# Attention scores from fp32r pairs in 32-row quadrants instead of bf16 triples stacked through memory

**Profile.** How to read it: one execution, slowest core, us unless ns; L and a number is a source line. 1 busy time by engine, 2 the same in 40 slices (tenths; PEclk the granted TensorE clock), 3 DMA queues, 4 the chain that set the end, 5 groups by cost and what they waited for, 6 DMA issues and landing times.

```text
span 532.6 us, 6690 instructions
## 1 busy us (share of the span) xinstructions
PE 446.6 (84%) x2331; PEld 260.1 (49%) x2331; DVE 374.1 (70%) x652; ACT 301.4 (57%) x543; POOL 133.8 (25%) x121
## 2 busy tenths in 40 slices
PE   6408100599999999999999989999999899999993
PEld 4303000122232323233234867887877776888883
DVE  3509300788888888888743989777897984868756
ACT  1502000177777777777799758887778676242220
POOL 9526200300000009100001954444433443000000
PEclk8858755599999999999999999999999999999998
DMA  4471221000000000000002300200000000000000
GB/s 158 114 197 62 91 78 81 12 1 2 1 1 2 1 1 2 1 1 2 2 2 61 98 0 2 79 1 1 1 1 1 1 0 2 1 0 2 1 20 20
DMA packets 9297, 14.67 MB, mean 28 GB/s; under 512 B 2501, under 2 KB 6857, under 8 KB 8977
## 3 DMA queue, kind: packets, MB, share of 16 engines
q1 hardware_dynamic: 9265, 14.26, 8.7%
HBM read 12.07 MB, written 2.10 MB: 27 GB/s over the span
## 4 chain that ended last, share of the span: by engine, by line
PE 66%; DVE 16%; issue 10%; DMA 5%; ACT 2%; SPq 1%; POOL 0%; DVEq 0%; ACTq 0%; POOLq 0%
PE psum L654 11%; PE psum L643 10%; PE psum L614 9%; DVE neg_max L918 6%; PE psum L833 5%; PE psum L733 3%; PE psum L734 3%; PE psum L746 3%; PE psum L735 3%; PE psum L747 3%; PE psum L748 3%; PE psum L818 3%; DMA q_stack<-kept_q 3%; PE psum L820 3%; PE psum L819 3%
## 5 line engine op out<-in xcount | busy, mean ns | idle before, releaser
L918 DVE TENSOR_REDUCE neg_max<-psum 128x1 f32<-128x1024 f32 x128 | 150.0, 1217 | 34.8 <-PE psum L614 34.1
L496 ACT ACTIVATE probs<-psum 128x512 f32<-128x512 f32 x256 | 138.4, 599 | 49.4 <-PE psum L643 48.2
L614 PE MATMUL psum<-k_stack,q_stack 128*128 128x512 bf16 x256 | 79.9, 397 | 24.5 <-DMA q_stack<-kept_q 17.1
L1120 DVE TENSOR_TENSOR hid<-gelu,psum 128x512 f32<-128x512 f32 (+1 forms) x102 | 69.1, 685 | 27.1 <-ACT gelu L522 22.7
L446 POOL TENSOR_TENSOR hid_lo<-hid,hid_hi 128x512 fp32r<-128x512 f32 (+1 forms) x51 | 66.5, 1304 | 82.5 <-ACT hid_hi L506 82.1
L643 PE MATMUL psum<-q_stack,k_stack 128*128 128x512 bf16 x256 | 86.4, 383 | 0.3 <-ACT probs L496 0.3
L506 ACT CAST hid_hi<-hid 128x512 fp32r<-128x512 f32 (+1 forms) x102 | 62.9, 616 | 18.8 <-DVE hid L1120 17.6
L522 ACT ACTIVATE gelu<-psum 128x512 f32<-128x512 f32 (+1 forms) x102 | 61.1, 599 | 16.8 <-PE psum L735 16.1
L654 PE MATMUL psum<-probs,v_strip 128*32 128x512 f32 x512 | 68.2, 605 | 0.2
L643 PEld LDWEIGHTS psum<-q_stack,k_stack 128*128 128x128 bf16 x256 | 20.8, 98 | 69.5 <-ACT probs L496 53.5
L614 PEld LDWEIGHTS psum<-k_stack,q_stack 128*128 128x128 bf16 x256 | 22.5, 99 | 59.4 <-DMA q_stack<-kept_q 17.3
(11 more groups left out here) (147 smaller groups left out, 642.4 us busy)
## 6 DMA issues: line engine op xcount, KB each, us to landing
ctx_rows<-in_ctx SPq DMA_DIRECT2D x5, 640.0 KB, 15.8
k_stack<-kept_k SPq DMA_DIRECT2D x1, 1728.0 KB
q_stack<-kept_q SPq DMA_DIRECT2D x3, 384.0 KB
w_rows<-in_L_ffn_w_weight SPq DMA_DIRECT2D x1, 1024.0 KB, 5.6
q_stack<-kept_q SPq DMA_DIRECT2D x3, 288.0 KB
kept_k<-k_parts SPq DMA_DIRECT2D x3, 256.0 KB, 2.9
kept_q<-q_parts SPq DMA_DIRECT2D x6, 128.0 KB, 5.8
k_stack<-kept_k SPq DMA_DIRECT2D x1, 576.0 KB
```

The source lines that it names most:

```text
L496: nc.scalar.activation(probs[:, n % 2, hh, :], score_bank(i), ACT.Exp, scale=SCALE).then_inc(score_done, 1)
L614: last = mm(slot[:, HALF * n:HALF * (n + 1)], q_stack[:, half, h, P * b:P * (b + 1)], k_stack[:, h, HALF * n:HALF * (n + 1)], start=True, ...
L918: V.tensor_reduce(neg_max[:, u, i:i + 1], slot, axis=AX.X, op=ALU.max, negate=True).then_inc(vec_free, 1)
L1120: V.tensor_tensor(hid[0:rows, k % 3, :], gelu[0:rows, k % 2, :], cross_bank(k)[0:rows, :], ALU.mult).then_inc(xa_hid, 1)
```

**Timings so far.**

| | before |
|---|---|
| time, median of 3 runs (lowest to highest) | 535.74 us (533.64 to 924.61) |
| span of the profiled execution | 532.6 us |
| PE busy | 446.6 us (84%) |
| DVE busy | 374.1 us (70%) |
| ACT busy | 301.4 us (57%) |
| POOL busy | 133.8 us (25%) |
| PE busy from 0 to 60, 60 to 75, 75 to 100 us | 28.95, 0.00, 2.89 us |
| PE busy in 200 us of attention (100 to 300 us) | 196.15 us |
| PE busy from 320 to 440 us (ctx stage) | 116.68 us |

**Reference program.**

```python
def attention(x, qkv_w, qkv_b, proj_w, proj_b):              # H = 16, D = 8
    q, k, v = split_heads(x @ qkv_w + qkv_b)
    attn = softmax(einsum('bnhd,bmhd->bhnm', q, k) * D ** -0.5)
    return einsum('bhnm,bmhd->bnhd', attn, v).reshape(b, n, c) @ proj_w + proj_b

x = layernorm(x + attention(x))
x = layernorm(x + (gelu(x @ ctx.T) * (x @ ctx.T)) @ ctx)
x = layernorm(x + experts(x))    # softmax router, 2 of 4 groups, 2 of 8 experts, silu(gate) * up, then down
```

**Patch.** q and k are held as an fp32r high part and a low part. Each head has a quadrant of 32 partitions: the 8 columns stand three times in it (high by high, low by high, high by low), and two more rows hold the maxima against ones. The host lays the weights out with the columns repeated, so that one f32 projection writes the three copies of four heads in place, and the low copies come from a masked subtraction: the first three of 18 jobs on ScalarE and VectorE, the other 15 on GpSimd, which scales and subtracts. Nothing is written to memory and read back. x, ctx and the experts' weights are also laid out transposed by the host, so that the transposes of them on PE are gone, and GpSimd splits all of ctx and the experts' first weights from SBUF. PE issues halves of maximum tiles and scores of other quadrants in turn. The projection of the first half's attention moves from step 56 to step 38, and the buffers of hid_hi and hid_lo go from four to three.

```diff
-PARTS = 3
-PAIRS = PARTS * D
-MROW = PARTS * PAIRS
-ONES = 0x3F803F80
 GH = 4
 NG = H // GH
-VW = 32
+ROWS = 32
+QK_ROWS = 3 * D
+M_AT = QK_ROWS
+SC_ROWS = QK_ROWS + 2
+VW = D + 1
+OW = 32
 KB = N // P
 UNITS = 2 * NG
 STEPS = UNITS * KB
 MAX_TILES = UNITS * UT
 MAX_STEPS = STEPS - UT // 2
...
+PROJECTED = ([(K_PART, 0, 0), (Q_PART, 0, 0), (K_PART, 0, 1),
+              (K_PART, 1, 0), (K_PART, 1, 1), (Q_PART, 1, 0), (V_PART, 0, 0), (V_PART, 0, 1)]
+             + [(kind, g, h) for g in (2, 3) for kind, h in ((K_PART, 0), (K_PART, 1), (Q_PART, 0))]
+             + [(Q_PART, g, 1) for g in range(NG)])
+FAST = 3
+JOBS = len(PROJECTED)
+STAGE = 9
+BEFORE_MAX = 2
...
-PROJ = (56, 9)
+PROJ = (38, 9)
...
+def score_head(n, i):
+    lead = max_tile_of(min(UT + LEAD + 2 * n, MAX_TILES - 1))[2]
+    return (lead + 1 + i) % GH
+def stacks_for(u):
+    half, g = divmod(u, NG)
+    kinds = [(Q_PART, g, half), (K_PART, g, 0), (K_PART, g, 1)]
+    return max(PROJECTED.index(k) for k in kinds) + 1 - FAST
...
+            for half in range(2):
+                hs = slice(HALF * half, HALF * (half + 1))
+                sp.dma_start(x_T[:, hs], x_T_in[:, hs]).then_inc(x_T_here[half], 16)
+            sp.dma_start(late_w[:, :], late).then_inc(late_here, 16)
+            sp.dma_start(x_rows[:, :, :].rearrange("p t c -> p (t c)"), x_in).then_inc(x_here, 16)
 ...
-                        sp.dma_start(kept_k[part].rearrange("d h t -> h d t"), k_parts[:, part, :]).then_inc(k_kept, 16)
...
-                        sp.dma_start(kept_q[0, part].rearrange("d h t -> h d t"),
...
-                    stack_k(slice(0, GH), 0)
-                    stack_q(0, slice(0, GH), 0)
...
+            for n in range(CTX_LOADS):
+                a, b = PER * P * n, F if n == CTX_LOADS - 1 else PER * P * (n + 1)
+                sp.dma_start(ctx_T[:, a:b], ctx_T_in[:, a:b]).then_inc(ctx_T_here[n], 16)
+            for n in range(CTX_LOADS):
+                a, b = PER * n, PER * (n + 1)
+                sp.dma_start(ctx_rows[:, a:b, :].rearrange("p j c -> p (j c)"),
+                             ctx_in[:, C * a:C * b]).then_inc(ctx_here[n], 16)
+            sp.dma_start(ctx_rest[:, :], ctx_rest_in).then_inc(ctx_rest_here, 16)
             for u in range(UNITS):
                 half, g = divmod(u, NG)
...
+                sp.wait_ge(vec_free, VEC_AT["max rows", u] + 1)
+                for a in range(2):
+                    dst = q_stack[M_AT + a:P:ROWS, g, HALF * half:HALF * (half + 1)]
+                    sp.dma_start(dst.bitcast(f32), m_parts[:, u % 2, a, :].bitcast(f32)).then_inc(m_rows, 16)
             sp.wait_ge(pv_done, STEPS)
-            sp.dma_start(w13_rows_a[:, :, :], w13_view[:, 0:2 * NE, :]).then_inc(experts_here[0], 16)
             sp.wait_ge(o_read, UNITS)
...
-            sp.dma_start(w2_rows[:, :, :], w2.rearrange("e c i -> c e i")).then_inc(experts_here[2], 16)
+            half = NE * INTER
+            for n in range(2):
+                sp.dma_start(w13_T[:, half * n:half * (n + 1)], w13_in[:, half * n:half * (n + 1)]).then_inc(w13_here[n], 16)
+            sp.dma_start(w2_T[:, :], w2_in).then_inc(w2_here, 16)
...
-            first, later = slice(0, GH), slice(GH, H)
-            nc.gpsimd.memset(k_stack[64:P, first, :].bitcast(u32), ONES).then_inc(stack_set, 1)
-            nc.gpsimd.memset(q_stack[64:P, 0, first, :].bitcast(u32), 0).then_inc(stack_set, 1)
-            nc.gpsimd.memset(k_stack[64:P, later, :].bitcast(u32), ONES).then_inc(stack_set, 1)
-            nc.gpsimd.memset(q_stack[64:P, 0, later, :].bitcast(u32), 0).then_inc(stack_set, 1)
-            nc.gpsimd.memset(q_stack[64:P, 1, :, :].bitcast(u32), 0).then_inc(stack_set, 1)
...
+            for s, (kind, g, half) in enumerate(PROJECTED[FAST:]):
+                src = stage[:, s % STAGE, :]
+                pool.wait_ge(staged, s + 1)
+                if kind == V_PART:
+                    last = G.tensor_tensor(v_strip[:, HB * half:HB * (half + 1), :, 0:D],
+                                           src.rearrange("p (b h d) -> p b h d", h=H, d=D),
+                                           bias_v.rearrange("p (h d) -> p h d", d=D).unsqueeze(1).broadcast_to([P, HB, H, D]),
+                                           ALU.add)
+                else:
+                    link(G.tensor_scalar(pool_high[:, :], src, mask(kind), None, ALU.mult))
+                    last = G.tensor_tensor(stack_slice(kind, g, half), src, pool_high[:, :].bitcast(f32), ALU.subtract)
+                last.then_inc(pool_made, 1)
+                pool.wait_ge(pool_made, s + 1)
...
+                a, b = 4 * P * c, min(4 * P * (c + 1), F)
+                pool.wait_ge(ctx_T_here[min(b - 1, FB * P - 1) // (PER * P)], 16)
+                pool.wait_ge(ctx_T_here[min(a, FB * P - 1) // (PER * P)], 16)
+                link(G.tensor_copy(ctx_T_hi[:, a:b], ctx_T[:, a:b]))
+                G.tensor_tensor(ctx_T_lo[:, a:b], ctx_T[:, a:b], ctx_T_hi[:, a:b].bitcast(f32), ALU.subtract).then_inc(ctx_split, 1)
+            for c in range(CTX_CHUNKS):
+                a, b = 4 * c, min(4 * (c + 1), FB)
+                pool.wait_ge(ctx_here[(b - 1) // PER], 16)
+                pool.wait_ge(ctx_here[a // PER], 16)
+                link(G.tensor_copy(ctx_hi[:, a:b, :], ctx_rows[:, a:b, :]))
+                last = G.tensor_tensor(ctx_lo[:, a:b, :], ctx_rows[:, a:b, :], ctx_hi[:, a:b, :].bitcast(f32), ALU.subtract)
+                if b == FB:
+                    link(last)
+                    pool.wait_ge(ctx_rest_here, 16)
+                    link(G.tensor_copy(ctx_hi[0:FR, FB, :], ctx_rest[:, :]))
+                    last = G.tensor_tensor(rest_lo[:, :], ctx_rest[:, :], ctx_hi[0:FR, FB, :].bitcast(f32), ALU.subtract)
+                last.then_inc(rows_split, 1)
             for k in range(XA):
...
+            A.dma_start(early_w[:, :], early).then_inc(early_here, 16)
+            A.dma_start(rest_w[:, :], rest).then_inc(rest_here, 16)
+            sc.wait_ge(early_here, 16)
+            for j, (kind, g, half) in enumerate(PROJECTED):
+                sc.wait_ge(job_ready, j + 1)
+                if j < FAST:
+                    A.activation(fast_high[:, j, :], job_bank(j), ACT.Identity, bias=col(kind, g, True),
+                                 scale=mask(kind)).then_inc(fast_split, 1)
+                    continue
+                s = j - FAST
+                if s >= STAGE:
+                    sc.wait_ge(pool_made, s - STAGE + 1)
+                if kind == V_PART:
+                    A.copy(stage[:, s % STAGE, :], job_bank(j)).then_inc(staged, 1)
+                else:
+                    A.activation(stage[:, s % STAGE, :], job_bank(j), ACT.Identity, bias=col(kind, g)).then_inc(staged, 1)
...
+            sc.wait_ge(pool_made, JOBS - FAST)
             for n in range(STEPS):
                 for hh in range(GH):
-                    i = CTX_CHUNKS + GH * n + hh
+                    i = GH * n + hh
                     sc.wait_ge(score_ready, i + 1)
                     if n >= 2 and hh == 0:
                         sc.wait_ge(pv_done, n - 1)
-                    nc.scalar.activation(probs[:, n % 2, hh, :], score_bank(i), ACT.Exp, scale=SCALE).then_inc(score_done, 1)
+                    A.activation(probs[:, n % 2, score_head(n, hh), :], score_bank(i), ACT.Exp, scale=SCALE).then_inc(score_done, 1)
                 if n and n % KB == 0:
                     take_pv(n // KB - 1)
...
+            def project_in(j):
+                kind, g, half = PROJECTED[j]
+                pe.wait_ge(x_T_here[half], 16)
+                pe.wait_ge(early_here if j < FAST else rest_here, 16)
+                if j >= 3:
+                    if j - 3 < FAST:
+                        pe.wait_ge(fast_made, j - 2)
                     else:
+                        pe.wait_ge(staged, j - 3 - FAST + 1)
+                bank = job_bank(j)
+                if kind == V_PART:
+                    for b in range(HB):
+                        at = HALF * half + P * b
+                        last = mm(bank[:, P * b:P * (b + 1)], x_T[:, at:at + P], w_v, start=True, stop=True)
+                else:
+                    last = mm(bank, stack_weight(kind, g), x_T[:, HALF * half:HALF * (half + 1)], start=True, stop=True)
+                last.then_inc(job_ready, 1)
...
+            def max_half(slot, t, n):
+                half, g, hh, b = max_tile_of(t)
+                rows = slice(ROWS * hh, ROWS * hh + QK_ROWS)
+                at = HALF * half + P * b
+                return mm(slot[:, HALF * n:HALF * (n + 1)], q_stack[rows, g, at:at + P],
+                          k_stack[rows, g, HALF * n:HALF * (n + 1)], start=True, stop=True)
+            def stacks_ready(t):
+                if t == 0:
+                    pe.wait_ge(fast_made, FAST)
+                elif t % UT == 0:
+                    pe.wait_ge(pool_made, stacks_for(t // UT))
...
+                k = GH * n + i
+                hh = score_head(n, i)
```

(169 more changed lines are left out.)

578 lines of the change are left out of this document (193 added, 385 removed).

**Forecast.** The prediction took the operands' trip through memory to bound the opening and PE to pace attention. Opening, attention and ctx stage gave 535.7 - 51 - 12 - 6 = 467 us, range 453 to 484 us; 479 us without quadrant overlap.

**Outcome.** The edit cost 10.5% of the run time.

The kernel after takes 592.08 us (median of 4 runs, 587.41 to 593.27) against 535.45 us before: a ratio of 1.105, 95% interval 1.100 to 1.110. The span of its profiled execution is 591.3 us, against 532.6 us before. One of the four executions of the kernel before took 924.61 us, for which no run gives a reason, and the ratio leaves it out.

A forecast was written before the change was run, and what follows sets the result against it.

The forecast's parts named there:

- The opening: Before the first exponential: 28 GpSimd passes replace the trip through memory; exponentials begin at about 50 us, removing 51 us.
- the step that failed: Attention: if quadrant matmuls overlap, PE drops behind and VectorE sets the pace, near 2.85 us, last ten steps 2.45 us.
- The forecast gain itself: Attention: about 180 us in place of 192, 12 us more, lost if quadrant matmuls don't overlap.
- The rival: Attention: fp32r scores with 26 rows cost PE twice the bf16 ones, adding 154 us, about 633 us; slower 0.02.
- The rest of the sum: Ctx stage: 48 weight transposes leave PE, upper bound 13 us, counted as 6 us; expert stage unchanged.

**Why the prediction was wrong.**

The prediction was 467 us, within 453 to 484 us. The kernel after took 592.1 us and the kernel before 535.5 us: slower, where faster was forecast.

**The main cause.** TensorE ran attention at 1.2 instead of 2.4 GHz, because the new scores and maxima use only 24 or 26 of its 128 rows. The granted clock from 60 to 340 us was 0.50, against 0.99 from 100 to 300 us before, with PE busy 94% of the time. With scores and maxima taken over all 128 rows, in the same number and order, it was 0.99 and the kernel took 516.6 us (ratio to before 0.965, 0.963 to 0.967), although matmuls no longer overlapped. With the low matmuls all in one quadrant of 32 rows, so that they did not overlap either, it was 0.50 and 660.8 us. In the kernel before, cutting the rows from 128 to 32 made executions of 560 to 697 us; in the shortest, the only one traced, the clock was 0.50 from 100 to 140 us with PE busy, and full from about 156 us on. Products with v of 32 columns (594.9 us) and a start at full clock (601.9 us, the clock lost again after some 5 us) changed nothing for the better. Which measure of its load TensorE's clock goes by was not found: four full-height matmuls more in each step (722.3 us), or scores alone over all rows (748.3 us), left it at 0.50.

The Trainium skill's page "TensorE: Matmul & The Clock Gate", section "Part 1: The HAM clock gate", says that the clock gate is set by how busy PE has been recently. By that rule, as it stands, the kernel after would run attention at full clock; its trace shows a PE busy 94% of the time at half clock. The two differ and the measurement decides: here a busy PE was not enough.

**The opening: right in mechanism and gain, with two errors that cancel.** The prediction took away the trip through memory and put 28 GpSimd passes of 1307 ns in its place, for a first exponential at about 50 us and a gain of 51 us. The first exponential started at 54.4 us instead of 104.3 us, a gain of 49.9 us. It came 4 us later than forecast: from 12.6 us on, the passes and the gaps between them took 41.8 us instead of 37, with 1.56 us for a scaling and 1.26 us for a subtraction. But the kernel before began 3 us later than the 101 us that the prediction put down for it.

**Attention: the step that failed.** The prediction said that attention would gain 12 us if matmuls on different quadrants overlap, and lose nothing if they don't. It lost 110.8 us (181.9 to 292.7 us). The step that failed is that PE would drop behind VectorE and ScalarE, so that VectorE would set a pace of 2.45 to 2.85 us a step. The clock was put at full without a word: the only price for an fp32r matmul came from the ctx stage, said to take about 1.3 us for six (1.4 us in its trace), and those have 128 rows and run at full clock. In the kernel after PE set the pace instead, at 4.57 us a step: between 60 and 340 us ScalarE waited 147.4 us for its scores and VectorE 98.3 us for its maximum tiles. Overlap did happen: in the trace a maximum and a score of other quadrants start together, as in these lines of the kernel after (start, length, engine, what).

```profile
205.96 0.79 PE L565 MATMUL psum<-k_stack,q_stack 24*128 24x512 f32 x1
...
205.96 0.79 PE L600 MATMUL psum<-q_stack,k_stack 26*128 26x512 f32 x1
```

At half clock it could not make up: the products with v, of which only the weights got narrower, went from about 1.05 to 1.90 us a step, and the eight other matmuls, measured from start to start without overlap, from 0.22 to 0.43 us each. The Trainium skill's page "TensorE: Matmul & The Clock Gate", section "Part 3: Packing small matmuls", gives matmuls on different rows as running side by side; the trace agrees that they do, and shows that it doesn't pay for the clock here.

The forecast gain itself was also too large. It set 180 us against 192 us, from 3.0 us a step; the kernel before took 181.9 us, 2.84 us a step. Reaching 180 us would have brought 2 us, not 12.

**The rival: the right size by the wrong cause.** The prediction's way to a slower time was that fp32r scores of 26 rows cost twice as much, 633 us, held unlikely by 2 in 100. Each did cost about twice as much per matmul, but by the clock and not by the type: with 128 rows and full clock an fp32r score took 400 ns against 383 in bf16. The clock hit every matmul in the stretch, also the products with v, which that rival left as they were.

**The rest of the sum.** Taking the experts' transposes out of the ctx stage was to give 6 us; the stage went from 162.7 to 161.2 us, 1.5 us. The kernel after enters it at half clock; entering at full clock, with all rows, it took 159.2 us (272.3 to 431.5 us), so the term came to 3.5 us at most, together with the other edits to that stage. The waits for VectorE at the start of a ctx step (its first weight load and matmul) went from 12.7 us before to 15.2 us in that run.

**What stays open.** At full clock, but without overlap, the new order of attention took 3.41 us a step against 2.84 before, 36.3 us in all. In that run VectorE waited 44.1 us for a maximum tile (60 to 265 us), and 16.2 us in the kernel before (110 to 290 us); in turn TensorE's weight loads for the next tile waited for VectorE's maxima, 38.4 us against 1.9 us. The new order of issue, in which a tile's two halves stand around a score, is a likely reason, but it wasn't isolated. Nor was it seen what overlapping quadrants would take at full clock, since no run with them kept it for more than two steps; and with all rows no two matmuls start together. So the gain of 12 us is refuted for the kernel as built, not for a PE that keeps its clock.

**What to carry to other kernels.**

Before making matmuls lower, ask whether TensorE will keep its clock: a PE that was busy 94% of the time ran at half clock for 280 us because its scores and maxima used 24 to 26 rows, and the kernel with the same number of matmuls over all 128 rows took 75 us less. A price read from a trace holds only at the clock of its stretch, so when an edit changes the shape of most matmuls of a stage, price the whole stage at both clocks, also the matmuls that it leaves alone. And read the granted clock of the trace after first: here it told in one line where most of the 111 us had gone (74.5 us of them came back with the clock).

**What the runs showed of the hardware.**

- A load of low matmuls can have two outcomes. The kernel before with 32 rows took very different times in four executions (560 to 697 us, mean clocks of 0.87 to 0.69) and, in the one traced, its clock rose after four full-height transposes and then held. The kernel after lost a full clock in about 5 us, with 24 to 26 rows, overlapping quadrants and nine columns in the products with v. Which of these makes the second load unable to hold was not separated.
- In the kernel after, four extra full-height matmuls a step, or scores alone at full height, did not bring the clock back (0.50 from 60 to 440 and from 60 to 480 us). Scores and maxima at full height did (0.99 from 60 to 265 us).
- At half clock, matmuls of 24 and of 128 rows in turn start 0.72 us apart, and matmuls of one height in one quadrant 0.43 us apart. The weight load of 0.28 us stood in the open in the first case and not in the second; the run with scores over all rows, which has the first case in every step with maxima, was the slowest of all, 748.3 us.
- On GpSimd a scaling of 128x512 by a column took 1.56 us and a subtraction 1.26 us, while the plain conversion of the same size took 0.61 us.
